# A Mamba-2 scan whose masked scores, partial y and state update lie in PSUM, and an MLP that scales its turned x in place

## The edit

The masked scores `g_mask` move from SBUF to the bank that holds the scores. The product of the carried state and the sums with the skip term and `yi` alternate between `y_part`, now in PSUM bank 0, and `y` in SBUF. The state's update is written to bank 1 instead of the bank of `yx`, and no longer waits for `yx` to be read. The MLP's turned x goes to banks 6 and 5 and is scaled and shifted in place there; the SBUF tile `d_xT` is gone. Waits move with the banks: the chunk's front waits for the last chunk's mask products, the MLP's turn for the decays.

```diff
--- before.py
+++ after.py
@@ -189,14 +189,12 @@
                 p_xT_hi, p_xT_lo = (sb(n, [P, KD, GT], F32R, ctx=before) for n in ("p_xT_hi", "p_xT_lo"))
             decay, mix = mid("decay", [P, NH, P]), mid("mix", [P, NH, P])
             H, Hd = mid("H", [NS, NH, HD]), mid("Hd", [NS, NH, HD])
-            g_mask = mid("g_mask", [P, P])
             pre_bt = mid("pre_bt", [P, GROUP, NS])
 
             with ExitStack() as conv:
                 xs_prefix = sb("xs_prefix", [P, CT, GT], ctx=conv)
                 o_xT_hi, o_xT_lo = (sb(n, [P, KD, GT], F32R, ctx=conv) for n in ("o_xT_hi", "o_xT_lo"))
             d_xn, xo = mid("d_xn", [P, PAIR, D]), mid("xo", [P, PAIR, D])
-            d_xT = mid("d_xT", [P, KD, PT])
             d_xT_hi, d_xT_lo = mid("d_xT_hi", [P, KD, PT], F32R), mid("d_xT_lo", [P, KD, PT], F32R)
             d_h = mid("d_h", [P, RING, PT])
             d_h_hi, d_h_lo = mid("d_h_hi", [P, RING, PT], F32R), mid("d_h_lo", [P, RING, PT], F32R)
@@ -226,9 +224,11 @@
         y_w = gu[1][:, 0:2 * PIECES * P]
         w_amax, w_inv = ([gu[1][:, 2 * BANK + at + 64 * j:2 * BANK + at + 64 * j + NB] for j in range(2)] for at in (0, 128))
         ip, tr, sc, yx, seg, yi = banks[0:3], banks[2], banks[3], banks[4], banks[5:7], banks[7]
+        y_part, hu = banks[0], banks[1][0:NS, :]
+        g_mask = sc[:, 2 * P:3 * P]
         z_banks = yi, seg[1], yi, ip[1]
 
-        d_tr, d_fc, d_pj = (banks[0:2], banks[3:5]), ((banks[0], banks[5]), (banks[3], banks[5])), (banks[1], banks[4])
+        d_tr, d_fc, d_pj = ((banks[6], banks[5]), banks[3:5]), ((banks[6], banks[5]), (banks[3], banks[5])), (banks[1], banks[4])
 
 
         h_banks = (banks[7], banks[0]), (banks[1], banks[2])
@@ -1380,6 +1380,7 @@
             pe.wait_ge(xs_ready, OWN * CT + CT)
             pe.wait_ge(c_landed, 16)
             pe.wait_ge(bt_ready, ch)
+            pe.wait_ge(mix_ready, ch * 2)
             bT = xs_own[0:NS, CT - 1, tile(ch)]
             a = da[:, OWN, ch * NH:(ch + 1) * NH]
             pe.matmul(sc[:, 0:P], bT, c_low[:, tile(ch)], start=True, stop=True)
@@ -1461,29 +1462,28 @@
             if ch + 1 < GROUP:
                 pe.wait_ge(end_ready, ch + 1)
                 pe.wait_ge(bt_ready, ch + 1)
-                pe.wait_ge(yx_used, ch + 1)
-                pe.matmul(yx[0:NS, :], bt[:, 0:NS], dtx_end[:, :, :].rearrange("p h e -> p (h e)"), start=True, stop=True)\
+                pe.matmul(hu, bt[:, 0:NS], dtx_end[:, :, :].rearrange("p h e -> p (h e)"), start=True, stop=True)\
                   .then_inc(hu_ready, 1)
 
         def chunk_dve(dve, ch):
             yc = Chain(dve, y_chain, ch, 2)
             dve.wait_ge(edec_ready, ch + 1)
             dve.wait_ge(yx_ready, ch + 1)
-            dve.wait_ge(ss_ready, ch)
-            dve.tensor_tensor(heads(y), heads(yx), spread(edec[:, 0:NH], HD), ALU.mult).then_inc(yx_used, 1)
+            dve.tensor_tensor(heads(y_part), heads(yx), spread(edec[:, 0:NH], HD), ALU.mult).then_inc(yx_used, 1)
             dve.wait_ge(yx_used, ch + 1)
             dve.wait_ge(skip_ready, ch + 1)
-            yc.done(dve.tensor_tensor(heads(y), heads(y), skip[:, :, :], ALU.add))
+            dve.wait_ge(ss_ready, ch)
+            yc.done(dve.tensor_tensor(heads(y), heads(y_part), skip[:, :, :], ALU.add))
             dve.wait_ge(yi_ready, ch + 1)
-            yc.done(dve.tensor_tensor(y, yi, y, ALU.add))
+            yc.done(dve.tensor_tensor(y_part, yi, y, ALU.add))
             yc.close()
             dve.wait_ge(z_used, GROUP)
             dve.wait_ge(yT_ready, ch)
-            dve.tensor_tensor(yg, y, sz[:, ch, :], ALU.mult).then_inc(yg_ready, 1)
+            dve.tensor_tensor(yg, y_part, sz[:, ch, :], ALU.mult).then_inc(yg_ready, 1)
             if ch + 1 < GROUP:
                 dve.wait_ge(hd_ready, ch + 1)
                 dve.wait_ge(hu_ready, ch + 1)
-                dve.tensor_tensor(H[:, :, :], heads(yx[0:NS, :]), Hd[:, :, :], ALU.add).then_inc(h_ready, 1)
+                dve.tensor_tensor(H[:, :, :], heads(hu), Hd[:, :, :], ALU.add).then_inc(h_ready, 1)
 
 
         def y_norm_pe(pe, ch):
@@ -1565,8 +1565,7 @@
             pe.wait_ge(d_xn_ready, h + 1)
             if h == 0:
 
-                pe.wait_ge(conv_ready, 2 * CT)
-                pe.wait_ge(z_used, GROUP)
+                pe.wait_ge(decay_ready, GROUP * 2)
             for kt in range(KD):
                 for n in range(PAIR):
                     m = pe.transpose(d_tr[h][kt][:, tile(n)], d_xn[:, n, kt * P:(kt + 1) * P], ident[:, :])
@@ -1577,7 +1576,7 @@
             dve.wait_ge(d_xlo_ready, h * KD)
             for kt in range(KD):
                 dve.wait_ge(d_xt_ready, h * KD + kt + 1)
-                dve.tensor_scalar(d_xT[:, kt, :], d_tr[h][kt][:, 0:PT], ln2_wc[:, kt:kt + 1], ln2_bc[:, kt:kt + 1],
+                dve.tensor_scalar(d_tr[h][kt][:, 0:PT], d_tr[h][kt][:, 0:PT], ln2_wc[:, kt:kt + 1], ln2_bc[:, kt:kt + 1],
                                   ALU.mult, ALU.add).then_inc(d_xa_ready, 1)
 
         def mlp_split_act(act, h):
@@ -1585,12 +1584,12 @@
             act.wait_ge(fc_ready, h * KFF)
             for kt in range(KD):
                 act.wait_ge(d_xa_ready, h * KD + kt + 1)
-                act.activation(d_xT_hi[:, kt, :], d_xT[:, kt, :], ACT.Copy).then_inc(d_xhi_ready, 1)
+                act.activation(d_xT_hi[:, kt, :], d_tr[h][kt][:, 0:PT], ACT.Copy).then_inc(d_xhi_ready, 1)
 
         def mlp_split_dve(dve, h):
             for kt in range(KD):
                 dve.wait_ge(d_xhi_ready, h * KD + kt + 1)
-                dve.tensor_tensor(d_xT_lo[:, kt, :], d_xT[:, kt, :], d_xT_hi[:, kt, :].bitcast(F32), ALU.subtract)\
+                dve.tensor_tensor(d_xT_lo[:, kt, :], d_tr[h][kt][:, 0:PT], d_xT_hi[:, kt, :].bitcast(F32), ALU.subtract)\
                    .then_inc(d_xlo_ready, 1)
 
 
@@ -1600,7 +1599,6 @@
                 if h == 0:
 
                     pe.wait_ge(low_ready_pool, len(BY_POOL))
-                    pe.wait_ge(decay_ready, GROUP * 2)
             q = h * KFF + n
             if n < KFF:
                 if q >= 2:
```

## What the kernel has to compute

```python
def step(h, inp):                       # over the sequence, 8 heads of 64, state 64
    dA_t, dtx_t, B_t, C_t = inp
    h = dA_t[:, :, None, None] * h + dtx_t[..., None] * B_t[:, None, None, :]
    y_t = jnp.einsum('bhpn,bn->bhp', h, C_t)
    return (h, y_t)
y = jnp.swapaxes(ys, 0, 1) + D_param[None, None, :, None] * xs
y = y.reshape(B, L, D_INNER) * _silu(z)
y = y * lax.rsqrt(jnp.mean(y * y, -1, keepdims=True) + EPS) * norm_w
x = x + jnp.einsum('ble,de->bld', y, out_proj_w)
# MLP
xn = _layernorm(x, ln2_w, ln2_b)
h = jax.nn.gelu(jnp.einsum('bld,fd->blf', xn, fc_w) + fc_b, approximate=False)
x = x + jnp.einsum('blf,df->bld', h, proj_w) + proj_b
```

## The kernel as it stood

| what | value |
|---|---|
| device time, median | 273.07 us |
| profiled execution | 272.96 us |
| span of the slowest core (core 2) | 271.2 us |
| spans of the 8 cores | 266.6 to 271.2 us |
| mean granted clock, core 2 | 0.937 |
| busy: TensorE, VectorE | 217.9 us (80%), 202.3 us (75%) |
| busy: ScalarE, GpSimd | 146.8 us (54%), 145.0 us (53%) |
| chain that ended last: TensorE, VectorE, ScalarE, GpSimd | 32%, 30%, 14%, 12% |

### One profiled run, no edit

How to read it: one execution, slowest core, us unless ns; L and a number is a source line. 1 busy time by engine, 2 the same in 40 slices (tenths; PEclk the granted TensorE clock), 3 DMA queues, 4 the chain that set the end, 5 groups by cost and what they waited for, 6 DMA issues and landing times.

```text
span 271.2 us, 3630 instructions; the slowest of 8 cores (266.6 to 271.2 us)
## 1 busy us (share of the span) xinstructions
PE 217.9 (80%) x1170; PEld 170.8 (63%) x1170; DVE 202.3 (75%) x423; ACT 146.8 (54%) x312; POOL 145.0 (53%) x205
## 2 busy tenths in 40 slices
PE   0046769699999996996979989999877968968685
PEld 0024557488789895783756346566777967745684
DVE  4799999968979699569788384788954578775571
ACT  2145454547778677689486643314454563614532
POOL 2376767724876859827774453774320154162530
PEclk9999875959999999899999977999799999979999
DMA  6998100000000000000000000000000000000001
GB/s 157 284 342 253 25 0 0 5 0 0 2 0 0 1 2 0 0 1 2 0 0 19 0 2 1 1 2 0 0 2 1 0 2 0 1 0 0 2 19 58
DMA packets 8050, 8.07 MB, mean 30 GB/s; under 512 B 2592, under 2 KB 7200, under 8 KB 8032
## 3 DMA queue, kind: packets, MB, share of 16 engines
q1 hardware_dynamic: 7216, 7.06, 8.9%
q10 hardware_dynamic: 816, 0.79, 1.0%
HBM read 7.19 MB, written 0.52 MB: 28 GB/s over the span
## 4 chain that ended last, share of the span: by engine, by line
PE 32%; DVE 30%; ACT 14%; POOL 12%; issue 9%; DMA 2%; ACTq 1%; SPq 0%; DVEq 0%; POOLq 0%
PE gu L300 6%; PE gu L302 5%; PE gu L301 5%; POOL hq L545 2%; DVE h_room L577 2%; POOL hq L548 2%; DVE h_room L644 2%; DMA w<-in_L_ffn_w_gate 2%; DVE w L403 2%; PE hT_ps L307 2%; DVE gu L317 2%; ACT d_h L1629 2%; DVE gu L619 2%; POOL own_room L1363 1%; ACT h_room L661 1%
## 5 line engine op out<-in xcount | busy, mean ns | idle before, releaser
L300 PE MATMUL gu<-gu_hi,f_xT_hi 128*128 128x512 f32 (+1 forms) x72 | 31.8, 442 | 3.7 <-DVE h_room L644 2.6
L301 PE MATMUL gu<-gu_lo,f_xT_hi 128*128 128x512 f32 (+1 forms) x72 | 30.1, 418 | 0.0
L302 PE MATMUL gu<-gu_hi,f_xT_lo 128*128 128x512 f32 (+1 forms) x72 | 30.0, 417 | 0.0
L545 POOL TENSOR_TENSOR hq<-h_magic,h_room 128x704 f32<-128x704 bf16 (+1 forms) x12 | 18.6, 1547 | 18.3 <-DVE h_room L644 18.3
L531 POOL TENSOR_TENSOR xq<-x_magic,f_xn 128x256 f32<-128x256 bf16 x12 | 8.3, 693 | 25.0 <-DVE f_xn L636 25.0
L300 PE MATMUL xd<-dn_hi,hT_hi 128*128 128x256 f32 x60 | 18.9, 316 | 1.4 <-ACT hT_lo L719 0.7
L300 PEld LDWEIGHTS gu<-gu_hi,f_xT_hi 128*128 128x128 f32 x72 | 15.5, 215 | 7.2 <-DVE h_room L644 3.3
L307 PE MATMUL gu<-ident,wq 128*128 128x128 f32 x24 | 5.4, 368 | 16.7 <-POOL wq L418 15.3
L301 PE MATMUL xd<-dn_lo,hT_hi 128*128 128x256 f32 x60 | 17.4, 290 | 0.0
L302 PE MATMUL xd<-dn_hi,hT_lo 128*128 128x256 f32 x60 | 17.4, 290 | 0.0
L302 PEld LDWEIGHTS gu<-gu_hi,f_xT_lo 128*128 128x128 f32 x72 | 15.5, 215 | 2.6
(11 more groups left out here) (322 smaller groups left out, 778.6 us busy)
## 6 DMA issues: line engine op xcount, KB each, us to landing
in_raw<-in_L_attn_in_proj_w SPq DMA_DIRECT2D x1, 1160.0 KB, 12.4
fc_raw<-in_L_attn_fc_w SPq DMA_DIRECT2D x1, 1024.0 KB, 17.6
pj_raw<-in_L_attn_proj_w SPq DMA_DIRECT2D x1, 1024.0 KB, 18.9
X<-in_L_attn_x ACTq DMA_DIRECT2D x3, 256.0 KB, 12.6
w<-in_L_ffn_w_down SPq DMA_DIRECT2D x2, 352.0 KB, 9.4
out_raw<-in_L_attn_out_proj_w SPq DMA_DIRECT2D x1, 512.0 KB, 15.5
out_x<-X SPq DMA_DIRECT2D x4, 128.0 KB, 1.7
w<-in_L_ffn_w_gate SPq DMA_DIRECT2D x1, 384.0 KB, 3.6
```

Of the source, the lines that this page charges most:

```text
L300: pe.matmul(out, w_hi, m_hi, start=start, stop=False, skip_group_check=shared)
L301: pe.matmul(out, w_hi, m_lo, start=False, stop=False, skip_group_check=shared)
L302: return pe.matmul(out, w_lo, m_hi, start=False, stop=stop, skip_group_check=shared)
L545: pool.tensor_tensor(hq[:, odd, cols], h_magic[:, odd, cols], h[:, odd, cols], ALU.subtract)\
```

## A guess before measuring

The prediction took TensorE to set the scan's pace. Waits of 0.43 us, twice 0.18 us and 0.64 us, together 1.43 us with perhaps 0.2 us more, brought 273.07 to about 271.5 us, range 269.9 to 272.9.

## On the chip

Faster: a run takes 1.2% less time than it did.

The changed kernel takes 269.46 us (269.02 to 269.83, 4 runs) against 272.99 us before: ratio 0.9875, 95% interval 0.9856 to 0.9895, or 3.5 us less. The profiled execution took 269.2 us.

What follows compares the result with a forecast made beforehand.

Steps and rivals of the forecast that it cites:

- sum of TensorE's waits: Scan and MLP start: TensorE can give back only its own waits, together 1.43 us, perhaps 0.2 us more.
- Durations of VectorE: Contended VectorE instructions: sums fall 0.77 us each, mask products 0.43 us each, the pair of low parts 0.8 to 0.9 us.
- Most of VectorE's time turns into idle time: Four chunks of the scan: over 4 us of VectorE time is saved, but most becomes idle VectorE time.
- first chunk: First chunk of the scan: 0.43 us saved, the mask product standing ahead of GpSimd's work and TensorE's wait being 0.51 us.
- later two periods: Next two chunks of the scan: TensorE's wait for GpSimd's decayed input goes, 0.18 us in each.
- last chunk to the MLP: Ahead of the MLP's first product, which waits for the low parts: 0.64 us; perhaps 0.2 us more for last chunk's mask.
- TensorE's clock: An earlier start could move a half-clock stretch onto dense products: 1.4 us lost and more, about 274 us; slower: chance 0.08.

## Looking back

### Why the prediction was right in direction and wrong in size

I forecast 1.5 us less, 271.5 us; it is 3.5 us less, 269.46, outside the range that began at 269.9. About 1.1 of the missing 2.0 us are waits that my sum of TensorE's waits left out, and about 0.9 are time at half clock, for which the sum had nothing.

**Main cause.** VectorE instructions with all operands in SBUF no longer ran beside GpSimd, and two of those places stood in front of TensorE: the mask product and the MLP's low parts. With those two parts of the change alone the kernel took 269.77 us, with all of it 269.55 on the same chip. The path from the first decay sums to the end took 119.5 us on the slowest core before and 116.0 to 116.3 on the cores that set the time in two executions of the changed kernel: about 2.5 us of shorter waits at equal clock, and about 0.9 us net of time at 1.2 GHz. The mask part is shown by undoing it alone: 270.30 us, and a mean of the eight cores' spans of 267.7 us where the changed kernel has 264.0. The MLP part shows only in the path and in that mean: undone alone it cost 0.8 us between the last chunk's products and the second pair's turn and gave a mean of 265.1 us, but the kernel took 268.60 us, no more than with it.

**Durations of VectorE: right.** I expected each contended instruction to fall to the time of its uncontended form. The sum with the skip term went from 1.46 to 0.69 us, the contended mask product from 1.12 to 0.68, the pair of low parts from 1.82 to 0.74, a little more than I had put down. The contention itself can be read in the kernel before, from GpSimd's timeline on core 2:

```profile
170.99 1.05 POOL L1441 TENSOR_TENSOR xq<-f_xn,decay 128x512 f32<-128x512 f32 x1
172.00 1.49 POOL L1445 TENSOR_TENSOR Hd<-H,edec 64x512 f32<-64x512 f32 x1
```

VectorE's sum began at 171.13 us, GpSimd's product ended at 172.04, and the sum ended at 172.59, about one uncontended duration later. GpSimd's next instruction, started at 172.00, then took 1.49 us where it takes 1.03 with y in PSUM: each side waits for the other. The Trainium skill, "SBUF — State Buffer", section "Who interferes with whom", says that a VectorE instruction with two SBUF inputs contends with a GpSimd instruction that reads SBUF, and that the pair of ports they share is an exclusive lock. The trace agrees, to within 0.15 us.

**"Most of VectorE's time turns into idle time": right for y, and by that the y part is worth nothing.** With y put back in SBUF the chunk period stayed at 9.25 us, and the kernel took 266.56 us, nearly 3 us less than the changed kernel. Why less is open: at equal clock its path is 0.1 us longer, and the kernel with y and the update's bank both put back took 269.77.

**The sum of TensorE's waits, the first step that failed: 1.43 us where 2.55 was measured.** I took the idle time printed in front of TensorE's instructions. Term by term, from start to start at equal clock: first chunk 0.44 (I had 0.43); later two periods 0.35 each (I had 0.18); last chunk to the MLP 1.17 (I had 0.64, perhaps 0.2 more); the second pair's turn 0.24 (I had nothing). The idle time printed is less than what a wait costs, as groups that do not wait overlap, and groups counted as busy hold waits. From the start of `yi` to the state's update took 2.18 us, with 0.18 printed as idle, and takes 1.93 now, so this wait cost 0.25. In the last chunk `yi` took 2.35 us beside a mask product that ended at 191.43 us, 1.2 us into it, and takes 2.00 now:

```profile
190.06 1.37 DVE L1427 TENSOR_TENSOR mix<-decay,g_mask 128x512 f32<-128x512 f32 x1
...
190.24 2.35 PE L1458 MATMUL hT_ps<-f_xn,mix 128*128 128x64 f32 x16
```

Putting the mask back alone gave a period of 9.51 us, putting the MLP's x back alone 2.39 us to the first product instead of 1.81. In the first chunk the size was right, and so was the path by which the mask product holds up the scaled input and through it GpSimd; but I named only the wait of 0.51 us ahead of the state's update, which grew to 0.66. What fell was the wait of 0.83 us ahead of `yi`, on the same path, which I had passed over.

**TensorE's clock, the second step that failed: I named it only as the way to a slower kernel.** Before, every core ran most of 155 to 165 us at 1.2 GHz (granted clock 0.66 to 0.69), behind that wait of 0.83 us for the scaled input. The mask product stands ahead of it; with it shorter the wait is 0.39 us on seven of eight cores, and these keep 2.4 GHz. That takes 1.8 us from the update to the turned y and 0.2 to 1.05 us behind it. Filling this wait in the kernel before with five transposes that nobody reads removed the stretch on all cores and took the kernel from 272.82 to 270.65 us; with the mask back in SBUF the stretch was there on all cores again. The Trainium skill, "TensorE: Matmul & The Clock Gate", section "What's actually happening", says that a monitor sets the clock by how busy the engine has been, and that it does not start anew with the kernel. The first fits the filled wait; the second fits that, in a second execution of the changed kernel, one core fell and seven did not behind the same wait of 0.38 to 0.39 us, though no run here shows the monitor itself.

**Where the clock's gain went.** In the profiled execution of the changed kernel six cores had a stretch neither in the first chunk nor at the start of the MLP, and needed 112.7 us in the mean from the first sums to the end (111.7 to 114.1); before, the mean of the eight cores was 118.9 (117.9 to 119.6). The time is that of the slowest core, and in each profiled execution of the changed kernel two of the eight kept a stretch, in the first chunk or in the MLP (10.54 us there becomes 12.05). The core with the first chunk's stretch gained nothing from the clock there. Its 0.9 us come from the start of the MLP, where the slowest cores before had run at half clock too (11.70 us to the second pair's turn, 10.77 on cores at full clock) and it did not. The core with the MLP's stretch got 2.9 us back in the first chunk and gave 1.9 of them up from the start of the MLP on. Parts do not add for the same reason, as far as the traces show: 2.2 us for the clock alone and 2.5 us for the change without its mask make 3.5 together, not 4.7.

### What to carry to other kernels

Look for VectorE instructions with two SBUF inputs that overlap GpSimd and stand ahead of a TensorE wait, and move one operand to PSUM there. Where they do not stand ahead of one, as the sums of y here, the move only buys idle time. Price the gain from start to start of TensorE's instructions, not from the idle times printed in front of them, and look at the granted clock behind each wait before leaving the clock out of a sum. Where a wait is followed by a stretch of low granted clock, its price is the stretch, on every core, and a time that is the slowest of eight cores returns that price only when the last core is free of it. The mean of the cores' spans tells such parts apart where the slowest core does not.

### What the runs showed of the hardware

- The shorter the first chunk's wait, the fewer cores fell to 1.2 GHz behind it. At 0.83 us (0.98 on one core) all eight cores fell in the kernel before and with the mask in SBUF. With the mask in PSUM the wait was 0.38 to 0.39 us, and of eight cores one fell in each of two executions of the changed kernel (on one of the two the wait was 0.54 us), three with the two parts, and none with y or the MLP's x back in SBUF. With the wait filled none fell.
- On core 2 of the kernel before TensorE was busy for 4.78 of 5.00 us between 150 and 155 us and for 0.28 us between 156 and 157. The granted clock was 1.00 up to 158 us, 0.89 in the next microsecond and 0.50 from 159 to 165.
- A wait of 0.83 to 0.84 us ahead of the first chunk's state update, with the wait ahead of `yi` filled, left the clock at 1.00 on all eight cores.
- Five fp32 transposes cost 0.77 us in an otherwise idle place and saved 2.2 us of the whole.
